# Eight places for the groups of W2, and another spacing of the weight copies, in a two-layer transformer block

**Profile.** One profiled execution on the slowest core, in us unless ns is written; L12 is line 12 of the kernel. 1 busy time (PEld: TensorE's weight loads), 2 busy tenths in 40 slices (PEclk: granted clock), 3 DMA queues, 4 the chain that ended last, 5 costly groups with the idle time before them and its releaser, 6 DMA issues.

```text
span 3172.5 us, 45466 instructions; the slowest of 8 cores (3120.9 to 3172.5 us)
## 1 busy us (share of the span) xinstructions
PE 2827.3 (89%) x14752; PEld 1269.1 (40%) x14752; DVE 1516.7 (48%) x2737; ACT 1124.1 (35%) x1543; POOL 503.5 (16%) x605
## 2 busy tenths in 40 slices
PE   3665799989989899899998989999999999999998
PEld 1222343434434344343433434443434444444343
DVE  3544435534465353644534445454646464545332
ACT  3434334353443534434322332424333333333110
POOL 2222211110111101111111111111212111201000
PEclk7777899999999999999999999999999999999999
DMA  8789975858568585577878775667675756665863
GB/s 179 135 164 152 218 193 173 247 144 238 171 178 259 134 237 169 161 211 195 222 194 215 190 213 174 189 212 204 207 220 184 213 174 210 185 204 154 259 193 118
DMA packets 213066, 609.89 MB, mean 192 GB/s; under 512 B 24267, under 2 KB 47391, under 8 KB 205798
## 3 DMA queue, kind: packets, MB, share of 16 engines
q10 hardware_dynamic: 103296, 269.24, 30.1%
q1 hardware_dynamic: 86326, 281.46, 27.1%
q0 software_dynamic: 23216, 56.29, 12.5%
HBM read 579.25 MB, written 123.84 MB: 222 GB/s over the span
## 4 chain that ended last, share of the span: by engine, by line
PE 72%; DMA 12%; DVE 6%; issue 4%; ACT 3%; POOL 1%; ACTq 0%; SPq 0%; DVEq 0%; POOLq 0%
PE ps L696 34%; PE ps L719 14%; PE ps L892 10%; DMA sb_W2R<-scr_w 4%; PE ps L965 4%; DMA sb_W1R<-scr_w 3%; PE ps L865 3%; PE ps L935 2%; ACT sb_PX L1465 2%; DMA sb_TB<-ROPE 1%; PE ps L807 1%; DMA dx<-sb_XL 1%; DVE sb_ST L1078 1%; DVE sb_XR L1247 1%; PE ps L953 1%
## 5 line engine op out<-in xcount | busy, mean ns | idle before, releaser
L696 PE MATMUL ps<-sb_H,sb_W1R 128*128 128x512 bf16 x5504 | 1277.0, 382 | 59.0 <-DMA sb_W1R<-scr_w 37.5
L696 PEld LDWEIGHTS ps<-sb_H,sb_W1R 128*128 128x128 bf16 x5504 | 535.5, 99 | 676.8 <-issue 90.1
L719 PE MATMUL ps<-sb_W2R,sb_U 128*128 128x512 bf16 (+1 forms) x2728 | 694.9, 391 | 63.0 <-DMA sb_W2R<-scr_w 33.1
L1355 ACT ACTIVATE sb_GR<-ps,sb_CP 128x512 f32<-128x512 f32 x352 | 242.3, 688 | 822.8 <-PE ps L696 731.6
L1465 ACT ACTIVATE sb_PX<-ps 128x1024 bf16<-128x1024 f32 (+1 forms) x372 | 367.0, 990 | 470.0 <-PE ps L935 414.6
L1071 DVE SCALAR_TENSOR_TENSOR sb_U<-ps,sb_CP,sb_GR 128x512 bf16<-128x512 f32 x352 | 259.3, 747 | 476.5 <-PE ps L696 476.3
L719 PEld LDWEIGHTS ps<-sb_W2R,sb_U 128*128 128x128 bf16 (+1 forms) x2728 | 255.5, 99 | 376.0 <-issue 139.8
L892 PE MATMUL ps<-sb_QKV,sb_HT 128*128 128x512 bf16 x1536 | 375.7, 390 | 4.0 <-DVE sb_OT L1209 4.0
L1684 POOL TENSOR_TENSOR sb_SS<-sb_SS,sb_NH 128x8 f32<-128x8 f32 x128 | 210.6, 1645 | 719.0 <-DVE sb_SS L1142 719.0
L1191 DVE TENSOR_TENSOR sb_PX<-sb_PX,sb_MASKS 128x256 bf16<-128x256 bf16 (+1 forms) x312 | 136.3, 440 | 364.3 <-ACT sb_PX L1465 361.1
L1665 POOL TENSOR_SCALAR sb_ST<-sb_ST 128x1 f32<-128x1 f32 x128 | 65.0, 508 | 1357.6 <-DVE sb_ST L1088 1357.6
(11 more groups left out here) (94 smaller groups left out, 1999.3 us busy)
## 6 DMA issues: line engine op xcount, KB each, us to landing
sb_W1R<-scr_w ACTq DMA_DIRECT2D x320, 512.0 KB, 6.3
sb_W2R<-scr_w ACTq DMA_DIRECT2D x312, 256.0 KB, 5.3
sb_QKV<-scr_qkv SPq DMA_DIRECT2D x48, 1024.0 KB, 12.8
sb_XL<-dx SPq DMA_DIRECT2D x96, 512.0 KB, 6.3
dxp<-sb_XL SPq DMA_DIRECT2D x64, 512.0 KB, 5.7
sb_XL<-dxp SPq DMA_DIRECT2D x128, 256.0 KB, 9.0
sb_XR<-dxp SPq DMA_DIRECT2D x64, 512.0 KB, 13.3
scr_w<-W POOLq DMA_DIRECT2D x40, 512.0 KB, 13.2
```

What stands on the lines that cost most here:

```text
L696: mm = e.matmul(self.bank(b, 0, wide), self.W1R[:, col + dc * per:col + dc * per + wide], self.H2[:, dc * 512:(dc + 1) * 512], start=dc == ...
L719: mm = e.matmul(self.bank(k), self.U[0:rows, c * 512 + k * 128:c * 512 + (k + 1) * 128], self.W2R[0:rows, col:col + 512], start=c == 0, st ...
L1355: e.activation(self.GR[0:hi - lo, (s % 2) * 512:(s % 2 + 1) * 512], self.bank(b, lo, hi), AF.Gelu, bias=self.cp(f"b1g{l}_{s}", lo, hi)).th ...
```

**Timings so far.**

| | before |
|---|---|
| time, median of 3 runs | 3176.46 us |
| lowest and highest run | 3165.06, 3604.23 us |
| time of the profiled execution | 3174.01 us |
| span of its slowest core | 3172.5 us |
| spans of all eight cores | 3120.9 to 3172.5 us |
| TensorE busy | 2827.3 us, 89% |
| VectorE, ScalarE, GpSimd busy | 48%, 35%, 16% |
| bytes moved by DMA | 609.89 MB, mean 192 GB/s |

**Reference program.**

```python
def _layer(x, wqkv, qs, ksc, wo, lg, lb, w1, b1, w2, b2):
    ...
    x = x + o @ wo
    h = shift_token(x)
    ...
    h = h @ w1 + b1
    a, g = jnp.split(h, 2, axis=-1)
    h = a * jax.nn.gelu(g, approximate=False)
    x = x + h @ w2 + b2
    return x
for l in range(DEPTH):
    x = _layer(x, wqkv[l], q_scale[l], k_scale[l], wo[l], lg[l], lb[l], w1[l], b1[l], w2[l], b2[l])
```

**Patch.** W2R grows from four places to eight. Eight groups are asked for during the W1 half of a slot (at steps 20, 22, ..., 34) where it was four, and in the W2 half the load asked for at a pair of steps is that of seven groups ahead where it was three. A load waits for the group eight before it. The copies of the second layer's QKV and W1 weights, 28 pieces, are spread evenly from slot 1 to step 24 of slot 6, and the 22 pieces of W2 from there to step 30 of slot 8; before, they ran at three different spacings and ended eight steps before slot 8.

```diff
-    + [f"w1r{s}" for s in range(4)] + [f"w2r{s}" for s in range(4)] + [f"qkv{s}" for s in range(2)]
+    + [f"w1r{s}" for s in range(4)] + [f"w2r{s}" for s in range(8)] + [f"qkv{s}" for s in range(2)]
...
-        self.W2R = keep("W2R", 4 * 1024, BF16)
+        self.W2R = keep("W2R", 8 * 1024, BF16)
...
-        q.wait_ge(M[f"w2r{n % 4}"], (i, h // 2))
+        q.wait_ge(M[f"w2r{n % 8}"], (i, h // 2))
...
-        col = (n % 4) * 1024 + (c % 2) * 512
+        col = (n % 8) * 1024 + (c % 2) * 512
...
-        return f"w2r{n % 4}", (n % 4) * 1024
+        return f"w2r{n % 8}", (n % 8) * 1024
...
-                if h in (20, 22, 24, 26):
+                if h in range(20, 36, 2):
                     self.load_w2(load, q, i, (h - 20) // 2)
...
-                    if i < LAST - 1 or h // 2 + 3 < GRP:
-                        self.load_w2(load, q, i, h // 2 + 3)
+                    if h // 2 + 7 < (2 * GRP if i < LAST - 1 else GRP):
+                        self.load_w2(load, q, i, h // 2 + 7)
...
-        put(slot, 5 * slot, qkv + w1[1][:12])
-        put(5 * slot, 5 * slot + 11 * 13, w1[1][12:])
-        put(5 * slot + 11 * 13, 8 * slot - 8, w2[1])
+        put(slot, 6 * slot + 24, qkv + w1[1])
+        put(6 * slot + 24, 8 * slot + 30, w2[1])
...
-        elif n >= 4:
-            back = 12 if i == LAST - 1 and g >= GRP else 4
+        elif n >= 8:
+            back = 16 if i == LAST - 1 and g >= GRP else 8
```

**Predicted.** TensorE was taken to bound the kernel, with short idle time before its matmuls left to win; 25 (W2 waits) + 3 (clock) - 4 (W1 waits) = 24 us off 3176 gave 3152 us, range 3125 to 3182 us.

**Effect.** Run time went down by 1.3%.

| | before | after |
|---|---|---|
| median of four runs | 3172.27 us | 3129.91 us |
| lowest and highest run compared | 3165.06 to 3176.46 us | 3124.22 to 3133.71 us |
| span of the slowest core in the profile | 3172.5 us | 3127.0 us |
| spans of the eight cores | 3120.9 to 3172.5 us | 3096.5 to 3127.0 us |

The ratio after to before is 0.9872, with a 95% interval of 0.9842 to 0.9903: 1.3% faster. Without that run the median of before is 3168.08 us.

What follows compares the result with a forecast made beforehand.

Steps and rivals of the forecast that it cites:

- the main term: TensorE's waits for groups of W2, mostly between 1500 and 1900 us: about 25 of 33.1 us to go.
- other waits: Waits hidden behind the removed ones, VectorE's evictions or the other queue, would keep part of the gain away; no size given.
- W2 waits, 25 of 33.1 us to go: Whole run, mostly 1500 to 1900 us: seven steps of lead remove about 25 of TensorE's 33.1 us of W2 waits.
- Clock, 3 us: From 1600 to 1800 us: granted clock returning from 0.95 to 0.98 gives up to 6 us; 3 counted.
- W1 waits, 4 us more: Outside the start, 12.3 us: none gained, perhaps 4 us added by eight early W2 loads in ScalarE's queue.
- The rival, 2 us of delay for each of 16 W1 stages: Bunched W2 loads in each W1 stage's second half delay W1's loads, 32 us in all, about 3183 us; no separate chance.
- The thinned copies as a second source of gain: Second layer's W2 copies, closest together between 1500 and 1900 us, are thinned, helping remove W2 waits; no separate size.

Runs made afterwards that it cites:

- that run: One run of the unchanged kernel before, at 3604.23 us, left out of the ratios and ranges.

**Why the prediction was partly wrong.**

The direction, the mechanism of the main term and the range were right: the change gives the loads of W2 more lead (the time between the request and the use), the waits for them go, and the median time fell from 3172.27 to 3129.91 us, inside 3125 to 3182. The size was not: 24 us were forecast, and the mean span of the eight cores, each in one profiled execution, fell by 40.6 us. The forecast added 25 us of waits for W2 and 3 us of clock and took off 4 us for W1; measured were 29.2 us, 13.9 us and a gain of 4.7 us, less 7.2 us by which other waits grew, which the forecast named as possible and did not price.

The main cause of the measured outcome is the lead of W2's loads. A pair of steps, in which one group of W2 is multiplied, lasts about 3 us in the later slots (67 us over 22 pairs), so a load asked for three pairs ahead, as before, has about 9 us and one asked for seven pairs ahead about 21. In the kernel before, 379 of 3008 loads took over 9 us to land and none over 17.1, so four places gave waits and eight give none. With eight places and the early requests alone, and the copies of the weights spaced as before, the longest load took 20.2 us, the waits for W2 went from 29.2 to 0.0 us a core and the mean span from 3151.6 to 3111.5 us; the whole change has 3111.0.

- **W2 waits, 25 of 33.1 us to go: mis-sized, slightly.** All went, 33.1 us on the slowest core and 29.2 on average. The forecast let 8.1 us stand and gave no reason; none stood. It compared the lead with the usual landing time of 5 us, where the longest landing, 16.1 us on that core and 17.0 on all, is what sets how much lead is enough.
- **Clock, 3 us: this is the step that failed.** The forecast took only the stretch from 1600 to 1800 us and half of what its clock could give back. In the parts that fill this stretch, the W2 half of slot 6 and the W1 half of slot 7, the time that is not idle fell by 7.0 us, and elsewhere by 6.9 us more. The time at half clock fell from 303.7 to 276.5 us over the run, and the part of the span that is not idle time fell by 13.9 us. That idle time brings such a cost was shown apart: in the kernel before with W2's loads asked for one pair of steps ahead instead of three in slots 9 to 12, the W2 halves of these slots grew by 59.8 us for 41.8 us of idle time, their time at half clock by 48.3 us, and on the slowest core the same matmuls there took 258.0 instead of 241.1 us. The Trainium skill, "TensorE: Matmul & The Clock Gate", section "What's actually happening", says that the clock of the array passes in full or in half by how busy the engine has recently been. This trace agrees: in the W2 half of slot 6, where the kernel before waited 13.9 us for W2 on its slowest core, the granted clock was 0.89, and after, with no such wait, 0.97.
- **W1 waits, 4 us more: wrong in sign.** They fell by 4.7 us on average, 31.1 to 26.4. The early loads of W2 stand in the same queue as those of W1, and the waits for W1 did not grow by it. Outside slot 0 these waits were 7.0 us before, 5.8 us with the places alone and 3.0 us with the whole change, so the larger part of what was saved there goes with the new spacing.
- **The rival, 2 us of delay for each of 16 W1 stages from the bunched loads of W2: did not occur.** The 16 W1 halves together went from 1713.7 to 1708.3 us on average, those of slots 9 to 13 from 105.6 to 105.8 us each to 105.5; only slots 1 to 3 were longer, by 3.4 us in all.
- **The thinned copies as a second source of gain: true only alone.** The new spacing of the copies with four places gave a mean span of 3132.0 us, about half of the gain. On top of the places it gave nothing that can be seen. Nor were the copies the only crowd: with the second layer's W2 copies left out of the kernel before, the W2 half of slot 6 still waited 6.8 of 13.6 us.

What stays open: with six places and loads asked for five pairs of steps ahead, copies spaced as before, the waits for W2 were 0.8 us, yet the kernel took 3143.6 to 3154.65 us, and 3184.11 in one more run, against 3129.39 to 3132.61 with eight, and 9.1 of the 14.1 us between the mean spans came with 23.2 us more at half clock, for which 5.0 us more of idle time is little. So the split of the clock's share between these waits and something else that depth changes is not settled.

**What to carry to other kernels.**

Size a prefetch by the longest landing time in the trace against the time that its steps give, not by the median: here the median was 5 us, three pairs of steps gave 9, and the tail reached 17. Where a deeper prefetch and a smoother background traffic cure the same waits, expect one of the two gains and not their sum. In a kernel that TensorE bounds, price a microsecond of its idle time at more than one: here it was 59.8 / 41.8 = 1.43 with loads asked for late in four slots, and 40.6 / 26.7 = 1.52 in the change itself, the latter from one execution of each kernel.

**What the runs showed of the hardware that was not expected.**

- Time at half clock costs less than the same time standing still. With W2's loads asked for late in four slots, 61.2 us more of it over the run came with 24.2 us more of time that is not idle; between before and after, 27.2 us less came with 13.9 us less.
- Asking for loads of W2 earlier did not shorten them: the median over all cores rose from 4.9 us to 5.8, and the loads over 12 us from 100 to 128. Only the slack before their use grew.
- Two kernels with nearly equal idle time, 289.5 us with eight places for W2 and 294.5 with six, had 275.7 and 298.9 us at half clock, so idle time in total does not fix the granted clock. This was no single execution: averaged over the cores, the granted clock was 0.955 to 0.956 in the three runs of the first and 0.947 to 0.953 in the eight of the second.
